# Routed attention experts: per-tile query projection inside the attention loop instead of a projection of all tokens for each expert

**Profile.** One profiled execution on the slowest core, in us unless ns is written; L12 is line 12 of the kernel. 1 busy time (PEld: TensorE's weight loads), 2 busy tenths in 40 slices (PEclk: granted clock), 3 DMA queues, 4 the chain that ended last, 5 costly groups with the idle time before them and its releaser, 6 DMA issues. The chain is left out here.

```text
span 3941.8 us, 128182 instructions
## 1 busy us (share of the span) xinstructions
PE 3228.2 (82%) x54382; PEld 2106.8 (53%) x54382; DVE 2957.4 (75%) x3661; ACT 2518.8 (64%) x4870; POOL 598.6 (15%) x1574
## 2 busy tenths in 40 slices
PE   2999999489997997465855539999999999999638
PEld 1666666235554674122433426666666666666414
DVE  5999999358883113997353449999999999999653
ACT  1899999347776343332211219999999999999622
POOL 0001000021100000563003011111111111111220
PEclk7999999779998998898957759999999999999858
DMA  4000000300000000440005864555554545554410
GB/s 117 9 7 10 8 9 6 100 17 11 9 7 2 22 21 28 171 146 9 1 13 139 246 181 121 123 124 127 125 128 119 128 121 126 123 132 117 106 33 11
DMA packets 206648, 300.80 MB, mean 76 GB/s; under 512 B 91780, under 2 KB 136010, under 8 KB 205030
## 3 DMA queue, kind: packets, MB, share of 16 engines
q1 hardware_dynamic: 199446, 281.40, 27.6%
q10 hardware_dynamic: 2048, 6.29, 0.8%
q0 software_dynamic: 4592, 5.05, 0.5%
HBM read 223.72 MB, written 60.20 MB: 72 GB/s over the span
## 5 line engine op out<-in xcount | busy, mean ns | idle before, releaser
L862 ACT ACTIVATE channels_qk<-psum 128x512 f32<-128x512 f32 x3842 | 2061.4, 595 | 271.0 <-PE psum L705 186.0
L924 DVE TENSOR_REDUCE l2f_chunk_max<-psum 128x2 f32<-128x1024 f32 x1144 | 1327.6, 1220 | 66.2 <-PE psum L680 53.1
L924 DVE TENSOR_REDUCE chunk_max<-psum 128x2 f32<-128x1024 f32 (+2 forms) x832 | 916.9, 1158 | 110.1 <-PE psum L680 59.4
L680 PE MATMUL psum<-l2f_k_parts,l2f_q_parts 48*128 48x512 bf16 x2288 | 698.2, 388 | 42.4 <-DVE l2f_chunk_max L924 30.3
L705 PE MATMUL psum<-l2f_q_parts,l2f_k_parts 51*128 51x128 bf16 x8968 | 711.9, 218 | 1.9 <-ACT channels_qk L862 1.4
L726 PE MATMUL psum<-channels_qk,l2f_v_and_ones 128*9 128x128 f32 x17920 | 697.7, 274 | 12.3 <-issue 12.3
L680 PE MATMUL psum<-k_parts,q_parts 48*128 48x512 bf16 (+3 forms) x1664 | 424.6, 382 | 101.7 <-DMA q_parts<-q_rows_dram 72.0
L705 PEld LDWEIGHTS psum<-l2f_q_parts,l2f_k_parts 51*128 51x128 bf16 x8968 | 483.5, 94 | 38.1 <-ACT channels_qk L862 27.4
L726 PE MATMUL psum<-channels_qk,v_and_ones 128*9 128x128 f32 x12544 | 493.1, 276 | 0.6 <-ACT channels_qk L862 0.5
L705 PE MATMUL psum<-q_parts,k_parts 51*128 51x128 bf16 x6272 | 433.1, 219 | 30.6 <-DMA q_parts<-minus_max_rows 10.4
L726 PEld LDWEIGHTS psum<-channels_qk,l2f_v_and_ones 128*9 128x9 f32 x17920 | 386.4, 90 | 117.3 <-issue 18.2
(11 more groups left out here) (479 smaller groups left out, 3219.5 us busy)
## 6 DMA issues: line engine op xcount, KB each, us to landing
l2f_k_parts<-l2f_k_parts_dram SPq DMA_DIRECT2D x588, 192.0 KB, 3.7
l2f_v_and_ones<-expert_v_dram SPq DMA_DIRECT2D x144, 288.0 KB, 4.0
l1a_bc_rows<-ssm_rows_dram SPq DMA_DIRECT2D x32, 512.0 KB, 4.6
expert_v_dram<-l2f_v_and_ones SPq DMA_DIRECT2D x8, 1152.0 KB, 4.4
channels_qk<-ssm_rows_dram SPq DMA_DIRECT2D x16, 512.0 KB
expert_q_dram<-heads_out SPq DMA_DIRECT2D x8, 1024.0 KB, 7.5
l2f_q_parts<-l2f_gathered_q_parts SPq DMA_DIRECT2D x444, 16.0 KB
k_parts<-k_rows_dram ACTq DMA_DIRECT2D x32, 192.0 KB, 7.3
```

The source lines that it names most:

```text
L680: last = nc.tensor.matmul(c.ps[:, 2 * (n % 2) + j, 0:width], at.q[64 * j:64 * j + ROWS, tile % SLOTS, pair, :], kx(tile)[64 * j:64 * j + R ...
L862: nc.scalar.activation(at.prob[:, s % 4, j, 0:kts, :].rearrange("p k q -> p (k q)"), c.ps[:, ring.bank(i, n), 0:kts * 2 * P], ACT.Exp, sca ...
L924: v.tensor_reduce(at.mx[:, 4 * g + 2 * pp:4 * g + 2 * pp + 2, chunk], c.ps[:, 2 * (n % 2):2 * (n % 2) + 2, 0:span.width(tile, chunk)], X, ...
```

**Starting point.**

| what | before |
|---|---|
| time, median of 3 (lowest to highest) | 3928.61 us (3921.69 to 3930.07) |
| time of the profiled execution, and its span | 3943.5 us, 3941.8 us |
| busy over the span: TensorE, VectorE, ScalarE, GpSimd | 82%, 75%, 64%, 15% |
| maxima in the routed loop (L924, l2f_chunk_max) | 1,144 reductions, 32 a tile |
| moved by DMA over the whole span | 300.80 MB, 76 GB/s on average |

**Computes.**

```python
def _L2_ffn_ref(x, ...):            # x is the layer-normalised residual
    ...
    tp, ti = jax.lax.top_k(probs, TOP_K)      # TOP_K = 2 of NE = 8 experts
    ...
    def expert_step(acc, params):
        qw, qb_, kw, kb_, vw, vb_, ow, ob_, g = params
        q = (x @ qw.T + qb_).reshape(B, S, H, Dh).transpose(0, 2, 1, 3)
        k = (x @ kw.T + kb_).reshape(B, S, H, Dh).transpose(0, 2, 1, 3)
        v = (x @ vw.T + vb_).reshape(B, S, H, Dh).transpose(0, 2, 1, 3)
        scores = jnp.einsum('bhqd,bhkd->bhqk', q, k) * scale
        p = jax.nn.softmax(scores, axis=-1)
        o = jnp.einsum('bhqk,bhkd->bhqd', p, v)
        o = o.transpose(0, 2, 1, 3).reshape(B, S, E) @ ow.T + ob_
        return (acc + o * g[..., None], None)
```

**Change tried.** The queries are no longer projected in the preparation. The preparation stores the normalised tokens once (1 MB, for all experts), and for each expert the query weights with the bias as a further column (128x129 f32). In the loop GpSimd gathers normalised tokens instead of queries; TensorE turns them (in one bank together with the turned heads of the tile before, which had a place of its own), then multiplies them by the expert's query weights, and ScalarE adds the bias as it empties the bank. SyncE loads a 66 KB block of query weights a tile. The router no longer computes a row number per chosen expert. The bank turn has as many places a tile as before: "q" moves from step 12 to 17 of 32, "outT" of step 14 becomes "turn".

```diff
@@ Ring.due
-        if self.routed and s == 12:
-            names.append("q")
-        if self.routed and i > 0 and s in (14, 20):
-            names.append("outT" if s == 14 else "proj")
+        if self.routed and s in (14, 17):
+            names.append("turn" if s == 14 else "q")
+        if self.routed and i > 0 and s == 20:
+            names.append("proj")
@@ attention_loop, sync
+            def load_w_q(tile, e):
+                sp.dma_start(routed.w_q_now[:, tile % 2, :], routed.w_q_dram[bass.ds(e, 1)].rearrange("e p d -> (e p) d")).then_inc(w_q_loaded[tile % 2], 16)
...
                     load_later_max(i, g)
+                    if g == 0:
+                        load_w_q(i + 2, e)
...
@@ attention_loop, tensor
             def turn_heads(i, n):
-                pe.wait_ge(s2_read, ring.free_when(i, n))
                 pe.wait_ge(heads_ready, i + 1)
-                nc.tensor.transpose(c.ps[:, ring.bank(i, n), 0:P], c.heads[:, 0, :], c.ident[:, :]).then_inc(s2_ready, 1)
+                return nc.tensor.transpose(c.ps[:, ring.bank(i, n), 0:P], c.heads[:, 0, :], c.ident[:, :])
+
+            def turn_tokens(i, n):
+                pe.wait_ge(routed.gathered[i % 2], (i // 2 + 2) * 16)
+                return nc.tensor.transpose(c.ps[:, ring.bank(i, n), P:2 * P], routed.q[:, i % 2, :], c.ident[:, :])
+
+            def project_q(i, n, turned):
+                pe.wait_ge(s2_read, ring.free_when(i, n))
+                pe.wait_ge(s2_read, ring.read_when(i, turned))
+                pe.wait_ge(w_q_loaded[i % 2], (i // 2 + 2) * 16)
+                nc.tensor.matmul(c.ps[:, ring.bank(i, n), 0:P], routed.w_q_now[:, i % 2, 0:P], routed.turned[:, 1, :],
+                                 start=True, stop=True).then_inc(s2_ready, 1)
...
@@ attention_loop, scalar
-                elif name == "outT":
-                    nc.scalar.activation(routed.outT[:, :], bank[:, 0:P], ACT.Copy).then_inc(s2_read, 1)
+                elif name == "turn":
+                    first, last = 0 if heads else 1, 2 if tokens else 1
+                    nc.scalar.activation(routed.turned[:, first:last, :].rearrange("p a q -> p (a q)"), bank[:, first * P:last * P],
+                                         ACT.Copy).then_inc(s2_read, 1)
...
-                    nc.scalar.activation(routed.qT[:, :], bank[:, 0:P], ACT.Copy).then_inc(s2_read, 1)
+                    nc.scalar.activation(routed.qT[:, :], bank[:, 0:P], ACT.Identity, bias=routed.w_q_now[:, i % 2, P:P + 1]).then_inc(s2_read, 1)
...
@@ l2_router, vector (for each of the 2 chosen experts)
+                link(v.tensor_scalar(row[:, :], edge[:, :], index[:, 0:1], None, ALU.add))
...
-                    link(v.tensor_tensor(tmp[:, :, :], choice[:, k], per_column(order[:, :], E), ALU.mult))
-                    link(v.tensor_reduce(where[:, :], tmp[:, :, :], X, ALU.add))
-                    link(v.tensor_scalar(where[:, :], where[:, :], -float(T), float(E * T), ALU.mult, ALU.add))
-                    link(v.tensor_tensor(where[:, :], where[:, :], edge[:, :], ALU.add))
-                    link(v.tensor_scalar(row[:, k, :], where[:, :], index[:, 0:1], None, ALU.add))
@@ l2_prepare, sync
-                    sp.dma_start(bq[:, k, :], vector("L2_ffn_qb").to_broadcast([P, P])).then_inc(b_loaded[k], 16)
...
+                        sp.dma_start(w_q[64 * j:64 * j + 64, k, P:P + 1], vector("L2_ffn_qb").rearrange("e (p j d) -> j d p e", p=NPAIR, j=2)[j],
+                                     allow_slow_non_contiguous=True).then_inc(b_loaded[k], 16)
...
                     sp.dma_start(rt.w_out_dram[bass.ds(e, 1)].rearrange("e p d -> (e p) d"), wT[:, k, 3, :]).then_inc(o_stored[k], 16)
+                    sp.wait_ge(b_loaded[k], r * BIASES + BIASES)
+                    sp.dma_start(rt.w_q_dram[bass.ds(e, 1)].rearrange("e p d -> (e p) d"), w_q[:, k, :]).then_inc(o_stored[k], 16)
...
-                    sp.wait_ge(q_ready, done(4, e + 1))
-                    sp.dma_start(rt.q_dram[bass.ds(e * T, T), :].rearrange("(t p) d -> p t d", p=P), c.a).then_inc(q_stored, 16)
                     store_keys(at, sp, e, parts[k], parts_ready, done(1, e + 1), parts_stored[k])
+                    sp.wait_ge(o_stored[k], r * 32 + (32 + 32 * k))
                     load_biases(k, (e + 2) % E)
...
+                sp.dma_start(rt.n_dram[:, :].rearrange("(t p) d -> p t d", p=P), c.n[:, :, :]).then_inc(n_stored, 16)
                 each_expert(sp, stores)
...
@@ l2_prepare, tensor
                     pe.wait_ge(wT_ready, e * 3 + 3)
-                    pe.wait_ge(q_ready, done(4, e))
+                    pe.wait_ge(rest_ready, done(4, e))
                     project_channels(c, wT[:, k, 1, :], c.nT, 0, k_psum)
...
-                    pe.wait_ge(rest_ready, e * 4 + 4)
-                    project_tokens(c, c.nT, wT[:, k, 0, :], 0, q_psum)
@@ l2_prepare, vector
-                    dve.wait_ge(q_ready, done(4, e))
-                    v.tensor_copy(split_heads(bq_ordered[:, :]), head_order(bq[:, k, :])).then_inc(ordered, 1)
...
-                    dve.wait_ge(ordered, e + 1)
-                    dve.wait_ge(q_stored, done(16, e))
-                    for b in range(4):
-                        dve.wait_ge(q_psum, e * 4 + (b + 5))
-                        v.tensor_tensor(c.a[:, 4 * b:4 * b + 4, :], ps[:, b, :].rearrange("p (t d) -> p t d", t=4),
-                                        bq_ordered[:, :].unsqueeze(1).to_broadcast([P, 4, P]), ALU.add).then_inc(q_ready, 1)
```

More of the change, by code:

```diff
@@ L362, in fills @@
         if i == self.tiles:
-            return [(0, 0), (0, 1), "out", "outT", "proj"] if self.routed else ["out"]
+            return [(0, 0), (0, 1), "out", "turn", "proj"] if self.routed else ["out"]
         steps = 4 * self.span.steps(i)
@@ L462, in attention_loop @@
         last_y_stored = c.sem("attn_last_y_stored")
-        first_q_turned, first_q_copied = c.sem("attn_first_q_turned"), c.sem("attn_first_q_copied")
+        first_n_turned, first_n_copied = c.sem("attn_first_n_turned"), c.sem("attn_first_n_copied")
+        first_q_made, first_q_copied = c.sem("attn_first_q_made"), c.sem("attn_first_q_copied")
+        w_q_loaded = [c.sem(f"attn_w_q_loaded{k}") for k in range(2)]
         qparts_ready, w_out_loaded, y_stored = c.sem("attn_qparts_ready"), c.sem("attn_w_out_loaded"), c.sem("attn_y_stored")
@@ L544, in _ @@
                 first, second = expert(0), expert(1)
+                load_w_q(0, first)
+                load_w_q(1, second)
                 load_group(0, 0, first)
@@ L570, in _ @@
                 sp.wait_ge(q_loaded[1], (done * 2 + 2) * (QL // 4))
+                sp.wait_ge(w_q_loaded[0], done * 8 + 24)
+                sp.wait_ge(w_q_loaded[1], (done * 4 + 4) * 2)
                 sp.wait_ge(s2_read, ring.read_when(done, 4))
@@ L749, in project @@
                 pe.wait_ge(w_out_loaded, i * 16)
-                nc.tensor.matmul(c.ps[:, ring.bank(i, n), 0:P], routed.outT[:, :], routed.w_out_now[:, :], start=True, stop=True).then_inc(s2_ready, 1)
+                nc.tensor.matmul(c.ps[:, ring.bank(i, n), 0:P], routed.turned[:, 0, :], routed.w_out_now[:, :], start=True, stop=True).then_inc(s2_ready, 1)
             def side_work(i, g, name):
@@ L755, in side_work @@
                     turn_out(i, n)
-                elif name == "outT":
-                    turn_heads(i, n)
+                elif name == "turn":
+                    pe.wait_ge(s2_read, ring.free_when(i, n))
+                    if i > 0:
+                        turn_heads(i, n)
+                    turn_tokens(i, n).then_inc(s2_ready, 1)
                 elif name == "proj":
-                    project(i, n, ring.place(i, "outT"))
+                    project(i, n, ring.place(i, "turn"))
                 elif name == "q":
-                    pe.wait_ge(s2_read, ring.free_when(i, n))
-                    pe.wait_ge(routed.gathered[i % 2], (i // 2 + 2) * 16)
-                    nc.tensor.transpose(c.ps[:, ring.bank(i, n), 0:P], routed.q[:, i % 2, :], c.ident[:, :]).then_inc(s2_ready, 1)
+                    project_q(i, n, ring.place(i, "turn"))
                 else:
@@ L828, in _ @@
                     pe.wait_ge(routed.gathered[k], 16)
-                    nc.tensor.transpose(c.ps[:, ring.BANK0 + k, 0:P], routed.q[:, k, :], c.ident[:, :]).then_inc(first_q_turned, 1)
+                    nc.tensor.transpose(c.ps[:, ring.BANK0 + k, P:2 * P], routed.q[:, k, :], c.ident[:, :]).then_inc(first_n_turned, 1)
+                for k in range(2):
+                    pe.wait_ge(first_n_copied, k + 1)
+                    pe.wait_ge(w_q_loaded[k], 16)
+                    nc.tensor.matmul(c.ps[:, ring.BANK0 + k, 0:P], routed.w_q_now[:, k, 0:P], routed.turned[:, k, :],
+                                     start=True, stop=True).then_inc(first_q_made, 1)
             for g in range(lead):
@@ L851, in _ @@
             if routed:
-                turn_heads(done, 3)
+                pe.wait_ge(s2_read, ring.free_when(done, 3))
```

(46 more changed lines are left out.)

25 lines of the change are left out of this document (13 added, 12 removed).

**After the run.** New time over old: 0.9957, so close to no change.

| what | before | after |
|---|---|---|
| time, median of 5 (lowest to highest) | 3929.33 us (3921.69 to 3931.16) | 3911.80 us (3904.92 to 3919.58) |
| ratio to before, 95% interval | 1 | 0.9957 [0.9939, 0.9976] |
| profiled execution, and its span | 3943.5 us, 3941.8 us | 3919.58 us, 3917.9 us |
| moved by DMA over the span | 300.80 MB | 295.81 MB |

The change makes the kernel 17.5 us (0.43%) faster, the interval is 9 to 24 us. The profiled execution of before took 3943.5 us, more than any timed one, so the difference of the two traces (24 us) is more than the change gives; the kernel before was profiled twice more for that reason.

What follows compares the result with a forecast made beforehand. The prediction took the preparation as bound by DMA bytes and the loop by TensorE and VectorE, both nearly always busy. Its terms, -31 us in preparation and +10 us in the loop, gave -21 us: 3907 us, between 3888 and 3924.

Steps and rivals of the forecast that it cites:

- the preparation is held by its stores, not by its engines: Preparation: in 22 us TensorE is busy 14.8, VectorE 10.3, DMA engines 0.91 of the time, so bytes bind the stage.
- the stage is bound by its bytes, at about 250 GB/s: Preparation: eight query stores, 8.4 MB, go; net 6.8 MB at about 250 GB/s gives 27 us.
- the bytes of the query store are dearer than others: Preparation: query store lands 7.5 us after issue, the larger value store 4.4, so 31 us taken off instead of 27.
- The size of that gain, 31 us: Preparation: 27 us for net bytes, raised to 31 us less because the query store's bytes are dearer.
- The count of net bytes, 6.8 MB at 250 GB/s: Preparation: 8.4 MB of query stores go, one store's worth and 0.5 MB of query weights come; 27 us.
- nothing in the loop is free, 0.3 us a tile: Loop: TensorE busy 38.45 of 39 us, VectorE 37.75; the added projection costs 0.3 us a tile, 10 us for 35.
- turning heads and tokens in one bank saves a handover: Loop: one handover saved, so the added projection's 0.49 us a tile was put at 0.3 us.
- The moved places in the bank turn, feared at 1 us a tile or 35 us: Loop, rival: VectorE waits 35 us more; with only 18 us gained in preparation, 3946 us; slower overall had chance 0.09.
- the router's dropped operations weigh up the longer first query: Router and loop start: one more matmul and copy before the loop, set against the router's dropped small operations; no net size.

**Why the prediction was right.**

The forecast was 3907 us from two terms, 31 us less in the preparation of the experts and 10 us more in the attention loop. 3911.8 us was measured, 17.5 us less than before (interval 9 to 24), inside the range. Both terms have the right sign and about the right size, but the first was priced by bytes, which the runs do not bear out; that it came near is partly luck.

The main cause is the store. The preparation is held by its stores, and the change drops a store of 1 MB in rows of 512 B for each of 8 experts. With that store alone put back into the changed kernel, no engine work beside it, the preparation went from 226.8 to 256.4 us and the whole from a ratio of 0.9957 to 1.0033 of the kernel before, 30 us. With the projection and its four additions alone put back, the preparation took 222.8 us and the whole 0.9967 of the kernel before.

**That the preparation is held by its stores, not by its engines:** right, and shown by these two runs. How the DMA holds the stage can be read in the waits of the changed kernel, from the end of the slow start to the end of its compute (us in total, times, longest):

```profile
ACT l2f_part_hi L2400 <- DMA l2f_w_and_b_q<-in_L_ffn_qb_dram: 68.4, 3, 37.5
...
ACT l2f_other_hi L2400 <- DMA l2f_w_and_b_q<-in_L_ffn_qb_dram: 37.4, 3, 15.0
```

ScalarE waits 105.8 us for the experts' biases (one wait, of 37.5 us, began in the slow start): loads of 0.2 KB each, which SyncE issues behind the key stores of the expert two before it. (In the first trace of before the same waits are 101.0 us in 160.) SyncE's own issues take 18.4 of an expert's 21.0 us, and 21.2 of 23.5 us in the kernel before, where two key stores right behind the query store took 5.5 us to issue and not 2.2. With less ahead of them the biases land sooner. This reading of the chain is argued from the traces; no run took the biases or a store out of that order.

**That the stage is bound by its bytes, at about 250 GB/s:** this step missed. At that rate the 8.4 MB of the query stores are worth 34 us. Put back into the changed kernel in rows of 8 KB they added 12 us to the preparation (1.55 us per expert) and 17 us to the whole. The bytes alone are thus worth a third to a half of their price in the forecast.

**That the bytes of the query store are dearer than others:** right, and by more than the 4 us that the forecast added for it. The same 8 MB added 12 us in rows of 8 KB and 29.6 us in rows of 512 B (1.55 and 3.9 us per expert). The Trainium skill, "DMA: Bandwidth & Descriptors", section "Why small descriptors are slow (HBM only)", names a fixed cost for each packet beside its bytes; the two runs agree in direction.

**The size of that gain, 31 us:** somewhat too large. The preparation of the kernel before took 257.7, 248.6 and 250.2 us in three traces, the changed one 226.8 us and, with a second projection in the loop that does not touch it, 223.6 us: 27 us less by the means, 24 us without the first trace. The first trace held a stall of TensorE and VectorE in the first expert that the others did not have. The count of net bytes, 6.8 MB at 250 GB/s, gave 27 us, and this agreement is luck: the price per byte was too high, and it stood in for the rows. What came into the preparation was mis-sized too. The forecast took off only 0.5 MB of query weights for it, 2 us, and 4 us for the normalised tokens. But with the store alone put back into the changed kernel an expert took 25.0 us, against 23.8 in the kernel before: the new small loads and the stores of query weights cost 1.2 us per expert, 10 us for eight. So 3.9 us per expert went and 1.2 came, 2.7 us net or 22 us for eight; the rest of the 24 to 27 lies at the start and the end of the stage, where the traces differ most.

**That nothing in the loop is free, 0.3 us a tile:** right. VectorE's idle time before its maxima grew from 66.2, 62.3 and 66.3 us in three traces to 76.3 (72.3 to 76.8 in six traces with the new loop), the loop from 1401.2 us (mean of three) to 1408.0 us (mean of six with the new loop). The added projection made twice cost another 13.6 us of loop and 10 us of the whole. The loop thus gives back 7 to 10 us: 7 by the loop's own time, 10 by VectorE's idle time, and some 10 by the run with all of the old preparation beside the new loop, which took 17 us more than before, 9 of them in the preparation. That turning heads and tokens in one bank saves a handover, which brought the forecast's 0.49 us a tile down to 0.3, was not tested by a run of its own; the projection made twice cost 0.39 us a tile, less than its 0.49 us of busy time, with no handover saved. The moved places in the bank turn, feared at 1 us a tile or 35 us, cannot have cost more than these 7 to 10 us. A single pair of traces would have said 2 us (1405.5 and 1407.6), since the first trace of before had its slowest loop too.

**That the router's dropped operations weigh up the longer first query:** a small miss. The router is 2.4 us shorter (65.5 us in two of three traces before, 63.1 or 63.2 in six of seven with the new code; the third trace before has 59.4 and the seventh 57.0, again 2.4 apart, at a granted clock of 0.61 and 0.62 where the second trace before and the changed kernel have 0.53). The first query's added steps lie inside the preparation's time as cut here, and are in its 24 to 27 us.

The sum by the traces: 24 to 27 less in the preparation, 2.4 less in the router, 7 to 10 more in the loop, together 16 to 22 us less, and 17.5 were measured.

**What to carry to other kernels.**

This stage, with half-idle engines and DMA engines busy 0.91 of the time, was shortened by the stores that it no longer makes, not by the matmuls. Price a dropped store by its rows first and by its bytes second (1 MB cost 3.9 us in rows of 512 B and 1.55 us in rows of 8 KB, where 250 GB/s would say 4.2), price the small loads that come in its place, and look at what the issuing engine has behind it in its order. The price of the moved work is due where it lands, here in a loop whose TensorE has no free time. Before a stage's gain is read off two traces, compare each profiled execution with the timed ones; here one profiled execution of the kernel before was 14 us off the median, and its preparation and its loop were each up to 9 us longer than in another trace of the same kernel. The time per expert of the middle, cut behind the unsteady start, agreed within 0.03 us in all three. And look at what shares the DMA engines with the stage that you shorten: 32 small indirect stores cost this one 20 to 24 us, as much as the whole change gained in it.

**What was not expected of the hardware.**

While 32 indirect stores of 128 entries of 4 bytes were under way, the DMA engines moved 105 to 112 GB/s in all and were counted as fully busy (in one trace of the kernel before and in the changed kernel), against 227 GB/s in the corresponding stretch with one such store; the other 31 cost 24 us of the preparation. The Trainium skill, "DMA: Bandwidth & Descriptors", section "Queues, rings and completion order", says that each DMA engine takes turns between its queues a packet at a time; the traces fit that, but no run here separates it from a cost of the 4-byte writes themselves.

In one trace of three of the kernel before, TensorE's matmuls came 1.4 to 3.5 us apart for 25 us and VectorE stood still for 30.4 us, with nothing in the profile to wait for. VectorE's row of it (the number in brackets is the idle time before, "issue" that nothing shown ended it):

```profile
2113.52 1.23 DVE L2398 TENSOR_TENSOR l2f_v_and_ones<-psum,l2f_b_v 128x1024 f32<-128x1024 f32 x1 [30.36 <-issue]
```

It lay wholly within the time of the indirect stores, as the slow DMA of the other traces does. Why one execution stalls and the others only slow down stays open.

A store of 1 MB in 2,048 rows of 512 B is issued in 0.39 us, but the two stores issued right behind it on the same queue took 5.5 us to issue, against 2.2 us without it and 2.35 us behind the same bytes in 128 rows of 8 KB.
